# Reordering the last router chunks and the first expert groups across four engine queues

## The chip, the cores and the metric

The kernel runs on one core of a Trainium2 chip. The metric is the device time of one launch in microseconds (us). Before the change it is 581.43 us, the median of three runs (581.13 to 582.55). Each engine (TensorE or PE for matmuls, VectorE or DVE, ScalarE or ACT, GpSimd or POOL, SyncE or SP for transfers) works through its own queue of instructions in the order in which the program issues them, and semaphores tie the queues together.

## The reference

The input is x, 2 batches of 2048 tokens with 256 features, in float32. Two blocks follow each other:

```
x = x + attn(layernorm(x))     # linear attention with decay, 4 heads of 64, plus its own residual
x = x + ffn(layernorm(x))      # 8 experts, the best 2 of each token
```

The attention block computes v = n @ W_write.T, scans over the tokens with a state of 64 x 64 per head that decays by sigmoid(decay), reads it with the token's own vector, scales by exp(log_alpha) and returns n + reads @ W_read.T. The expert block:

```
probs = softmax(n @ gate_w.T)             # 8 experts
topk_probs, topk_idx = top_k(probs, 2)
h = gelu(n @ w1[expert] + b1[expert])     # 256 -> 1024
y = h @ w2[expert] + b2[expert]           # 1024 -> 256
out = sum over the two experts of y * prob
```

## The kernel before, in words

**Stage one** goes over 16 chunks (NCH) of 128 tokens of both batches. A chunk passes the attention, then the router, in a software pipeline: step n works on chunk n in its first parts and on chunk n-5 in its last. For chunk m the router part is, in order of dependence:

- PE `project(m)` (L1284, matmul L1294), DVE `residual(m)` (L830), `residual_stats(m)` (L836), `residual_moments(m)` (L844), then a scale and shift on POOL.
- ACT `normalise(m)` (L584) writes the normalised rows, PE `turn_normed(m)` (L1275) transposes them, ACT `normed_transposed(m)` (L563) copies them out, PE `score_experts(m)` (L1298) makes the logits, DVE `logits(m)` (L852) copies them.
- DVE `largest(m)` (L777) finds the two best experts and the shifted logits, ACT `exponential(m)` (L579) takes their exponential, DVE `choose(m)` (L790) makes a mask and `weigh_gates(m)` (L800) the sums.
- PE `rank(m)` (L1309) counts places with the mask, DVE `place(m)` (L807) makes slots and gates, POOL scatters the rows into a table in DRAM, sorted by expert (L501).

**Stage two** works on 46 tiles (NT) of rows of one expert each: a wide tile has 256 rows and four groups, a half tile 128 rows and two groups; the first four tiles (0 to 3) are wide. There are 142 groups (NG). For tile i: SP loads its rows, DVE `turn(i)` (L1096) transposes them, ACT `high_tile(i)` (L570) and DVE `low_tile(i)` (L1103) split them into a high and a low f16 part, DVE `prepare(i)` (L1079) fetches bias and gates of the tile's expert. For group g: PE does the first layer (L1474), ACT `gelu(g)` (L711, instruction L724), DVE `split(g)` (L1111, L1114 and L1116) makes high and low parts, and PE does the second layer (L1489, L1491). `pair(f, z)` on PE (L1453) interleaves the first layer of group f with the second of group z = f-3. DVE `finish(i)` (L1119) and ACT `scale(i)` (L728) end a tile, and POOL adds its rows to the output (L523).

The waits that tie them: the first layer of group f waits for gelu(f-2), since two buffers hold its result; at the first group of a tile it waits for low_tile. The second layer of group z waits for split(z). gelu of a tile's first group waits for prepare. Gelu and the exponential need different function tables on ScalarE, and a change of function brings an instruction ACT_TABLE_LOAD.

**The seam.** The router work of chunks 13, 14 and 15 (NCH-3 to NCH-1) is not done when stage one's loop ends, while tiles 0 to 3 can already start, from counts taken over the first eleven chunks (`early`, L981). The later tiles need a table over all chunks, made on DVE in five blocks: `count_wide` (L1013), `table_wide` (L1020), `count_half` (L1041), `table_half` (L1048), `place_half` (L1062). The rest of the router work, the first groups of stage two and these blocks are interleaved by an order that is written out by hand, once on each queue: ACT L735 to L754, DVE L1215 to L1264, PE L1496 to L1516. From the point where the hand-written order ends a loop over g goes on.

Of the kernel before, what the change touches and what calls it, by code (L numbers as in the profile page):

```python
# [37 lines left out]
NCH = T // P  # L38
# [26 lines left out]
NG = GROUP[NT]  # L65
# [42 lines left out]
def build(nc, x, w_write, w_read, decay, log_alpha, gate_w, experts, b1, b2, const, out):  # L108
    with ExitStack() as ctx:
# [422 lines left out]
        def _(a):  # L532
# [30 lines left out]
            def normed_transposed(m):  # L563

                reached(a, "mT_ps", m)
                reached(a, "logit_ps", m - 1)
                a.activation(xmT.rearrange("p b k t -> p (b k t)"), ps_mT.rearrange("p b k t -> p (b k t)"),
                             ACT.Copy).then_inc(S["mT_done"], 1)

            def high_tile(i):  # L570

                came(a, "turned_done", i)
                came(a, "h_ps", GROUP[max(i - 1, 0)] - 1)
                n = rows_of(i)
                a.activation(turned[:, i % 2, 0, :, 0:n].rearrange("p k (g t) -> p k g t", t=SQ),  # L575
                             tileT[:, 0:KD * n].rearrange("p (g k t) -> p k g t", k=KD, t=SQ),
                             ACT.Copy).then_inc(S2["thi_done"], 1)

            def exponential(m):  # L579

                reached(a, "shifted_done", m)
                a.activation(shifted, shifted, ACT.Exp).then_inc(S["exp_done"], 1)

            def normalise(m):  # L584

                reached(a, "shift2_done", m)
                if m < 2:

                    a.wait_ge(setup_dve, 14)
                scattered(a, m - ROWS)  # L590
                for b in range(B):
                    last = a.activation(row[:, m % ROWS, b, 0:D], res_of(m)[:, b], ACT.Identity, scale=rs2[:, b:b + 1],
                                        bias=shift2[:, b:b + 1])
                last.then_inc(S["xm_done"], 1)
# [116 lines left out]
            def gelu(g):  # L711
                i = GROUP_TILE[g]
                came(a, "h_ps", g)
                if g == GROUP[i]:
                    came(a, "prep_done", i)
                if g == 0:
                    reached(a, "read_ps", NCH - 1)
                    reached(a, "state_ps", NCH - 2)
                came(a, "split_done", g - 2)
                n = rows_of(i)  # L720
                per = 2 * TILE // n
                for m in range(per):
                    mm = per * (g - GROUP[i]) + m
                    last = a.activation(act[:, g % 2, m * n:(m + 1) * n], ps_h[:, g % 2, m * n:(m + 1) * n],  # L724
                                        ACT.Gelu_apprx_tanh, scale=1.0 / WSCALE, bias=b1_cur[:, i % 2, mm:mm + 1])
                last.then_inc(S2["act_done"], 1)

            def scale(i):  # L728

                for u in units(i):  # L730
                    came(a, "ybias_done", u)
                    a.activation(yout[:, u % 4], yout[:, u % 4], ACT.Copy,  # L732
                                 scale=gate_cur[:, u % 8:u % 8 + 1]).then_inc(S2["yout_done"], 1)

            exponential(NCH - 3)  # L735
            gelu(0)
            normed_transposed(NCH - 2)
            gelu(1)
            high_tile(1)
            gelu(2)  # L740
            normalise(NCH - 1)
            exponential(NCH - 2)
            gelu(3)
            normed_transposed(NCH - 1)
            gelu(4)
            exponential(NCH - 1)
            for g in range(5, NG + 3):
                if g < NG:
                    gelu(g)
                if g + 3 in STARTS:  # L750
                    high_tile(STARTS[g + 3])
                i = GROUP_TILE[g - 3]
                if g - 3 == GROUP[i + 1] - 1:
                    scale(i)  # L754

        @block.vector
        def _(v):
# [19 lines left out]
            def largest(m):  # L777

                reached(v, "logit_done", m)
                for b in range(B):  # L780
                    last = v.max(top[:, b], logit[:, b])
                last.then_inc(S["top_done"], 1)
                reached(v, "top_done", m)
                v.tensor_tensor(shifted, logit, top[:, :, 0:1].to_broadcast([P, B, E]),
                                ALU.subtract).then_inc(S["shifted_done"], 1)
                for b in range(B):
                    last = v.max_index(top_at[:, b], top[:, b], logit[:, b])
                last.then_inc(S["top_at_done"], 1)

            def choose(m):  # L790

                reached(v, "top_at_done", m)
                v.tensor_tensor(pick[:], const_of("experts").unsqueeze(1).unsqueeze(1).to_broadcast([P, B, 2, E]),
                                top_at[:, :, 0:2].unsqueeze(3).to_broadcast([P, B, 2, E]),
                                ALU.is_equal).then_inc(S["pick_done"], 1)
                reached(v, "pick_done", m)
                reached(v, "rank_ps", m - 1)
                v.tensor_tensor(mask[:], pick[:, :, 0], pick[:, :, 1], ALU.add).then_inc(S["mask_done"], 1)

            def weigh_gates(m):  # L800

                reached(v, "exp_done", m)
                v.tensor_reduce(esum, shifted, AX.X, ALU.add).then_inc(S["esum_done"], 1)
                reached(v, "mask_done", m)
                v.tensor_tensor(masked, shifted, mask[:], ALU.mult).then_inc(S["masked_done"], 1)
# [207 lines left out]
            def count_wide():  # L1013

                reached(v, "base_done", NCH - 1)
                link(v.tensor_tensor(spare, base[:], firsts, ALU.subtract))
                link(v.tensor_scalar(spare, spare, float(1 - TILE), None, ALU.add))
                count_tiles(spare, "step", TOK // TILE)
# [77 lines left out]
            def turn(i):  # L1096

                v.wait_ge(rows_ld[i % 2], 16 * NQ * (i // 2 + 1))
                came(v, "tlo_done", i - 1)
                w = slice(0, KD * rows_of(i))  # L1100
                v.transpose(tileT[:, w], tile_rows[:, i % 2, w]).then_inc(S2["turned_done"], 1)  # L1101
# [111 lines left out]
            chunk_queries(1)  # L1213
            stage_one(step, 3)
            m = NCH - 3  # L1215
            turn(1)
            largest(m)
            choose(m)
            prepare(0)
            weigh_gates(m)  # L1220
            residual(NCH - 1)
            residual_stats(NCH - 1)
            residual_moments(NCH - 1)
            split(0)
            place(m)
            low_tile(1)
            logits(m + 1)
            largest(m + 1)
            choose(m + 1)
            split(1)  # L1230
            weigh_gates(m + 1)
            prepare(1)
            split(2)
            place(m + 1)
            split(3)
            logits(m + 2)
            largest(m + 2)
            choose(m + 2)
            split(4)
            turn(2)  # L1240
            weigh_gates(m + 2)
            place(m + 2)
            for g in range(5, NG + 3):
                i = GROUP_TILE[g - 3]
                if g - 3 == GROUP[i + 1] - 1:
                    finish(i)
                if g < NG:
                    split(g)
                if g + 4 in STARTS:
                    turn(STARTS[g + 4])  # L1250
                if g + 3 in STARTS:
                    low_tile(STARTS[g + 3])
                if g + 2 in STARTS:
                    prepare(STARTS[g + 2])
                if g == 5:
                    count_wide()
                if g == 6:
                    table_wide()
                if g == 8:
                    count_half()  # L1260
                if g == 9:
                    table_half()
                if g == 10:
                    place_half()  # L1264

        @block.tensor
        def _(pe):
# [228 lines left out]
            pair(0, None)  # L1496
            turn_normed(NCH - 2)
            project(NCH - 1)
            pair(1, None)
            rank(NCH - 3)  # L1500
            score_experts(NCH - 2)
            pair(2, None)
            pair(3, 0)
            rank(NCH - 2)
            turn_normed(NCH - 1)
            pair(4, 1)
            score_experts(NCH - 1)
            pair(5, 2)
            rank(NCH - 1)
            for g in range(6, NG + 3):  # L1510
                i = GROUP_TILE[min(g, NG - 1)]
                if g < NG and (i + 1) % NE == 0 and i + 1 < NT and g == GROUP[i + 1] - 1:
                    if i + 1 == NE:
                        pe.wait_ge(half_done, 1)
                    load_experts(i + 1)
                pair(g if g < NG else None, g - 3)  # L1516
# [32 lines left out]
```

## Time and profile before

| what | value |
|---|---|
| median of 3 runs | 581.43 us (581.13 to 582.55) |
| the profiled execution, its own time | 581.43 us |
| its span | 579.6 us |
| PE busy | 530.9 us, 92% |
| DVE busy | 444.3 us, 77% |
| ACT busy | 333.6 us, 58% |
| POOL busy | 245.1 us, 42% |

The span is the time between the first and the last instruction of the profiled execution; the time of a run is 1.8 us longer. Busy time is what an engine spends inside instructions. Stage two starts at 182.84 us with pair 0. In a row of the timeline the bracket at the end gives how long the engine stood idle before the instruction and who released it.

### The profile page before, as it was taken

The numbers are of one execution on the slowest core, as the hardware profiler recorded it, in microseconds if no ns is written. First come the engines' busy times: TensorE is split into PE (matmuls) and PEld (weight loads), VectorE is DVE, ScalarE is ACT, GpSimd is POOL, SyncE is SP. The second block draws the span as 40 slices with busy tenths as digits, with TensorE's granted clock in tenths as the row PEclk, the third lists the DMA queues.
The fourth block names the chain that finished last, engine by engine and source line by source line (L and its number), as shares of the span: only waits on it lengthen the run. The fifth ranks groups of instructions, "written<-read, shape, count | busy, mean of one in ns | idle before, by whom it ended". The sixth has DMA issues, their size and how long they took to land. (4 is left out here: it accounts for less than half of the span.)

```text
span 579.6 us, 17385 instructions
## 1 busy us (share of the span) xinstructions
PE 530.9 (92%) x5182; PEld 417.3 (72%) x5182; DVE 444.3 (77%) x1314; ACT 333.6 (58%) x827; POOL 245.1 (42%) x305
## 2 busy tenths in 40 slices
PE   6777888999989998999999999999999999999990
PEld 5666666787868765777777777777777777777760
DVE  5879788999986999778778777777777677777760
ACT  5788777898955834455555545444545445555530
POOL 3334876788865752333233322233333233323233
PEclk7999898999999999999999999999999999999996
DMA  4568866666523542544444334444443344333432
GB/s 123 190 204 293 265 194 185 213 212 236 195 76 119 137 94 39 84 67 71 67 69 65 64 60 68 74 75 76 75 76 66 69 68 70 65 61 63 68 46 27
DMA packets 85142, 63.31 MB, mean 109 GB/s; under 512 B 54208, under 2 KB 77376, under 8 KB 85056
## 3 DMA queue, kind: packets, MB, share of 16 engines
q1 hardware_dynamic: 71472, 44.21, 30.0%
q0 software_dynamic: 13296, 18.00, 16.9%
q8 instruction: 48, 0.79, 0.6%
q14 instruction: 38, 0.31, 0.2%
q10 hardware_dynamic: 288, 0.00, 0.0%
HBM read 37.56 MB, written 24.62 MB: 107 GB/s over the span
## 5 line engine op out<-in xcount | busy, mean ns | idle before, releaser
L1474 PE MATMUL psum<-arena,weights 128*128 128x256 f16 (+1 forms) x2208 | 278.4, 248 | 2.8 <-ACT arena L724 2.3
L1474 PEld LDWEIGHTS psum<-arena,weights 128*128 x2208 | 187.5, 98 | 79.8 <-issue 3.8
L523 POOL DMA_INDIRECT out<-arena,tile_in x71 | 113.2, 1594 | 251.9 <-ACT arena L732 161.8
L1489 PE MATMUL psum<-weights,arena 128*128 x568 | 214.6, 379 | 1.4 <-DVE arena L1116 1.4
L724 ACT ACTIVATE arena<-psum,b_cur 128x256 f32<-128x256 f32 (+1 forms) x368 | 131.9, 424 | 138.4 <-PE psum L1474 131.3
L1491 PE MATMUL psum<-weights,arena 128*128 x568 | 154.8, 273 | 0.0
L1116 DVE TENSOR_TENSOR arena<-arena 128x512 f16<-128x512 f32 x142 | 98.3, 692 | 4.9
L1114 DVE CAST arena<-arena 128x512 f16<-128x512 f32 x142 | 64.3, 453 | 33.9 <-ACT arena L724 33.2
L501 POOL DMA_INDIRECT sent_rows<-arena,tiny x64 | 68.8, 1075 | 26.6 <-issue 21.3
L1489 PEld LDWEIGHTS psum<-weights,arena 128*128 128x128 f16 x568 | 55.6, 98 | 7.8 <-issue 2.0
L1491 PEld LDWEIGHTS psum<-weights,arena 128*128 128x128 f16 x568 | 55.6, 98 | 4.5
L732 ACT ACTIVATE arena<-arena,gate_cur 128x256 f32<-128x256 f32 x71 | 33.5, 504 | 32.9 <-DVE arena L1129 32.9
L1124 DVE SCALAR_TENSOR_TENSOR arena<-psum,arena 128x256 f32<-128x256 f32 x71 | 27.8, 421 | 22.4 <-PE psum L1491 22.3
L1294 PE MATMUL psum<-wrT,arena 128*128 128x256 f32 x128 | 35.8, 428 | 10.0 <-ACT arena L633 10.0
L764 DVE SCALAR_TENSOR_TENSOR weights<-weights 128x1024 f16<-128x1024 f32 x32 | 38.9, 1217 | 7.1 <-ACT weights L560 7.1
L1101 DVE STREAM_TRANSPOSE tileT<-arena 128x512 f32<-128x512 f32 (+1 forms) x46 | 26.9, 585 | 22.2 <-DMA arena<-sent_rows 22.1
L560 ACT ACTIVATE weights<-weights 128x1024 f16<-128x1024 f32 x32 | 34.2, 1069 | 12.4 <-DVE weights L764 12.4
L1294 PEld LDWEIGHTS psum<-wrT,arena 128*128 128x128 f32 x128 | 25.4, 209 | 16.7 <-ACT arena L633 13.3
L575 ACT ACTIVATE arena<-tileT 128x512 f16<-128x512 f32 (+1 forms) x46 | 24.5, 533 | 15.4 <-DVE tileT L1101 15.2
L1129 DVE SCALAR_TENSOR_TENSOR arena<-psum,arena 128x256 f32<-128x256 f32 x71 | 27.6, 418 | 0.7
L1108 DVE TENSOR_TENSOR arena<-tileT,arena 128x512 f16<-128x512 f32 (+1 forms) x46 | 25.9, 563 | 0.0
L1358 PE MATMUL psum<-ww,arena 128*128 128x256 f16 x192 | 23.9, 275 | 1.6 <-DVE arena L887 1.4
(164 smaller groups left out, 610.9 us busy)
## 6 DMA issues: line engine op xcount, KB each, us to landing
weights<-in_experts SPq DMA_DIRECT2D x32, 512.0 KB, 4.9
arena<-sent_rows SPq DMA_DIRECT2D x100, 64.0 KB
arena<-in_b SPq DMA_DIRECT2D x46, 128.0 KB, 3.1
out<-arena SPq DMA_DIRECT2D x17, 256.0 KB, 5.7
arena<-in_x SPq DMA_DIRECT2D x16, 256.0 KB, 3.1
arena<-sent_rows SPq DMA_DIRECT2D x84, 32.0 KB
sent_rows<-pad SPq DMA_DIRECT2D x8, 265.0 KB, 4.7
tile_in<-sent_rows SPq DMA_DIRECT2D x71, 4.5 KB, 2.7
```

Source lines behind the costliest of these rows:

```text
L501: pool.indirect_dma_start(out=sent, out_offset=bass.IndirectOffsetOnAxis(ap=at_bk, axis=0), in_=row[:, m % ROWS, b, :], in_offset=None).th ...
L523: pool.indirect_dma_start(out=out, out_offset=bass.IndirectOffsetOnAxis(ap=at_u, axis=0), in_=yout[:, u % 4], in_offset=None, compute_op=A ...
L560: a.activation(halves[:, j * 2 * PIECE:j * 2 * PIECE + PIECE], weights[:, (j + 1) * PIECE:(j + 2) * PIECE], ACT.Copy, scale=WSCALE).then_i ...
L724: last = a.activation(act[:, g % 2, m * n:(m + 1) * n], ps_h[:, g % 2, m * n:(m + 1) * n], ACT.Gelu_apprx_tanh, scale=1.0 / WSCALE, bias=b ...
L732: a.activation(yout[:, u % 4], yout[:, u % 4], ACT.Copy, scale=gate_cur[:, u % 8:u % 8 + 1]).then_inc(S2["yout_done"], 1)
L764: v.scalar_tensor_tensor(out=halves[:, j * 2 * PIECE + PIECE:(j + 1) * 2 * PIECE], in0=weights[:, (j + 1) * PIECE:(j + 2) * PIECE], scalar ...
L1114: v.tensor_copy(h_hi[:, g % 4], act[:, g % 2]).then_inc(S2["hhi_done"], 1)
L1116: v.tensor_tensor(h_lo[:, g % 4], act[:, g % 2], h_hi[:, g % 4], ALU.subtract).then_inc(S2["split_done"], 1)
L1294: last = pe.matmul(ps_proj[:, b], readsT[:, s, b, k, 0:P], wrT[:, k], start=(k == 0), stop=(k == KD - 1))
L1474: last = pe.matmul(ps_h[:, f % 2, mm * n:(mm + 1) * n], w1_of(e_of[i], k, lo, per * (f - GROUP[i]) + mm), turned[:, i % 2, part, k, 0:n], ...
L1489: pe.matmul(to, h_hi[:, z % 4, at], w2_of(e_of[t], m), start=(m == 0), stop=(m == MF - 1), skip_group_check=True)
L1491: last = pe.matmul(to[:, 0], h_lo[:, z % 4, at], w2_of(e_of[t], m)[:, 0], start=False, stop=(m == MF - 1), skip_group_check=True)
```

## The change

The functions stay as they are; only the order in which three engines' queues call them around the seam is changed, and where the five table blocks stand.

- ACT: normed_transposed(14) comes first, then both exponentials 13 and 14, then gelu(0); normalise(15) comes before gelu(1), normed_transposed(15) before gelu(2), exponential(15) before gelu(3).
- DVE: the residual work of chunk 15 comes first; turn(1), prepare(0), split(0), low_tile(1), split(1), prepare(1) and split(2) come later among the router's steps. The loop starts at g = 3 instead of 5, and the table blocks stand at g = 3, 4, 6, 7, 8 instead of 5, 6, 8, 9, 10.
- PE: score_experts(14) and rank(13) come before pair(1), rank(14) before pair(2), turn_normed(15) before pair(3, 0), score_experts(15) before pair(4, 1), rank(15) before pair(5, 2).

```diff
@@ ScalarE
+            normed_transposed(NCH - 2)
             exponential(NCH - 3)
+            exponential(NCH - 2)
             gelu(0)
-            normed_transposed(NCH - 2)
+            normalise(NCH - 1)
             gelu(1)
             high_tile(1)
+            normed_transposed(NCH - 1)
             gelu(2)
-            normalise(NCH - 1)
-            exponential(NCH - 2)
-            gelu(3)
-            normed_transposed(NCH - 1)
-            gelu(4)
             exponential(NCH - 1)
-            for g in range(5, NG + 3):
+            for g in range(3, NG + 3):
@@ VectorE
             m = NCH - 3
-            turn(1)
-            largest(m)
-            choose(m)
-            prepare(0)
-            weigh_gates(m)
             residual(NCH - 1)
             residual_stats(NCH - 1)
             residual_moments(NCH - 1)
-            split(0)
+            largest(m)
+            choose(m)
+            weigh_gates(m)
             place(m)
-            low_tile(1)
             logits(m + 1)
             largest(m + 1)
             choose(m + 1)
-            split(1)
+            prepare(0)
             weigh_gates(m + 1)
-            prepare(1)
-            split(2)
             place(m + 1)
-            split(3)
+            split(0)
+            turn(1)
             logits(m + 2)
             largest(m + 2)
             choose(m + 2)
-            split(4)
-            turn(2)
+            split(1)
+            low_tile(1)
             weigh_gates(m + 2)
             place(m + 2)
-            for g in range(5, NG + 3):
+            prepare(1)
+            split(2)
+            for g in range(3, NG + 3):
...
-                if g == 5:
+                if g == 3:
                     count_wide()
+                if g == 4:
+                    table_wide()
                 if g == 6:
-                    table_wide()
+                    count_half()
+                if g == 7:
+                    table_half()
                 if g == 8:
-                    count_half()
-                if g == 9:
-                    table_half()
-                if g == 10:
                     place_half()
@@ TensorE
             pair(0, None)
             turn_normed(NCH - 2)
             project(NCH - 1)
+            score_experts(NCH - 2)
+            rank(NCH - 3)
             pair(1, None)
-            rank(NCH - 3)
-            score_experts(NCH - 2)
+            rank(NCH - 2)
             pair(2, None)
+            turn_normed(NCH - 1)
             pair(3, 0)
-            rank(NCH - 2)
-            turn_normed(NCH - 1)
+            score_experts(NCH - 1)
             pair(4, 1)
-            score_experts(NCH - 1)
-            pair(5, 2)
             rank(NCH - 1)
-            for g in range(6, NG + 3):
+            for g in range(5, NG + 3):
```

## Rows read from the trace of the kernel before

**Rows 1.** Busy time by stretch: length, then each engine (instructions), PEclk, DMA share, GB/s.
```profile
10.00:20.00 10.00, 7.99 (x82) 6.62 (x84) 8.99 (x27) 7.45 (x22) 1.67 (x6) 0.73 0.62 206
200.00:230.00 30.00, 26.22 (x198) 18.82 (x197) 28.24 (x95) 11.81 (x28) 12.98 (x11) 1.00 0.37 73
230.00:560.00 330.00, 330.00 (x3024) 253.42 (x3023) 244.41 (x565) 166.60 (x439) 102.01 (x64) 1.00 0.43 69
```

**Rows 2.** Timeline of PE, instructions with idle time before: start us, us, [idle <-releaser].
```profile
9.86 2.32 PE L1331 MATMUL psum<-consts,arena 128*128 128x128 f32 x8 [4.02 <-DVE arena L1162]
...
211.70 0.39 PE L1489 MATMUL psum<-weights,arena 128*128 x1 [0.98 <-DVE arena L1116]
...
221.93 0.50 PE L1474 MATMUL psum<-arena,weights 128*128 128x256 f16 x3 [2.29 <-ACT arena L724]
```

**Rows 3.** Timeline of PE, first instructions of pairs 0, 2, 6, 10, 12, 15.
```profile
182.84 1.48 PE L1474 MATMUL psum<-arena,weights 128*128 128x256 f16 x12 [0.39 <-issue]
184.15 0.60 PE L1281 MATMUL psum<-consts,arena 128*128 128x128 f32 x4
184.59 1.89 PE L1294 MATMUL psum<-wrT,arena 128*128 128x256 f32 x8
...
188.63 1.80 PE L1474 MATMUL psum<-arena,weights 128*128 128x256 f16 x15
...
199.80 0.49 PE L1474 MATMUL psum<-arena,weights 128*128 128x256 f16 x3
...
210.23 0.49 PE L1474 MATMUL psum<-arena,weights 128*128 128x256 f16 x3
...
216.85 0.50 PE L1474 MATMUL psum<-arena,weights 128*128 128x256 f16 x3
...
227.75 0.49 PE L1474 MATMUL psum<-arena,weights 128*128 128x256 f16 x3
```

**Rows 4.** Timeline of ACT around gelu 0 and normalise 15.
```profile
184.56 1.28 ACT L724 ACT_TABLE_LOAD   x1 [1.30 <-issue]
185.85 0.84 ACT L724 ACTIVATE arena<-psum,b_cur 128x256 f32<-128x256 f32 x2
...
190.86 1.09 ACT L592 ACTIVATE arena<-arena,tiny 128x256 f32<-128x256 f32 x2
191.97 1.28 ACT L582 ACT_TABLE_LOAD   x1
```

**Rows 5.** Timeline of DVE, 182 to 192 us: the router's steps and split 0.
```profile
182.09 0.20 DVE L781 MAX8 tiny<-tiny 128x8 f32<-128x8 f32 x2
...
183.05 0.17 DVE L798 TENSOR_TENSOR mask<-pick 128x16 bf16<-128x16 f32 x1
...
184.20 0.29 DVE L1089 COPY gate_cur<-tile_in 128x1 f32 x2
...
186.52 0.69 DVE L834 TENSOR_TENSOR arena<-psum,arena 128x512 f32<-128x512 f32 x1 [1.87 <-PE psum L1294]
...
188.27 0.39 DVE L1114 CAST arena<-arena 128x512 f16<-128x512 f32 x1
...
189.31 0.17 DVE L811 TENSOR_TENSOR tiny<-psum,base 128x16 f32<-128x16 f32 x1
...
189.93 0.68 DVE L1108 TENSOR_TENSOR arena<-tileT,arena 128x512 f16<-128x512 f32 x1
190.53 0.17 DVE L856 COPY tiny<-psum 128x16 f32<-128x16 f32 x1
...
191.72 0.17 DVE L798 TENSOR_TENSOR mask<-pick 128x16 bf16<-128x16 f32 x1
```

**Rows 6.** Count_wide to split 11 by stretch, then DVE's finish, turn 3.
```profile
202.81:224.02 21.21, 17.85 (x135) 12.70 (x134) 19.59 (x71) 7.52 (x18) 9.64 (x9) 1.00 0.36 72
...
204.40 0.76 DVE L1124 SCALAR_TENSOR_TENSOR arena<-psum,arena 128x256 f32<-128x256 f32 x2
...
212.54 0.70 DVE L1101 STREAM_TRANSPOSE tileT<-arena 128x512 f32<-128x512 f32 x1
```

## The prediction

> **What bounds the kernel now.** I read the busy time by stretch first [rows 1]. From 230 to 560 us TensorE is busy 330.00 of 330.00 us at a granted clock of 1.00: once the expert stage runs, nothing else counts. Every microsecond by which a pair of matmul groups is late at 230 us is a microsecond at the end, and nothing later can win it back. From 200 to 230 us TensorE is busy 26.22 us and VectorE 28.24 of 30. So the change can act only in the seam between the stages, and there VectorE is the fuller engine. The idle times of TensorE in the seam [rows 2] name it: 0.98 us before L1489 waiting for DVE L1116 and 2.29 us before L1474 waiting for ACT L724. All that the seam has to give back is about 3 us after 210 us, plus small ones. A first measure of the yardstick [rows 3]: pairs 6 to 9 start at 199.80 and the next at 210.23, so a full pair takes 2.61 us; a pair of first-layer groups alone takes 1.31 us (182.84 to 184.15).
>
> **The removal: two table loads.** ScalarE's order is now exponential 14 before gelu 0, and exponential 15 between gelu 2 and gelu 3. Function changes fall from five to three, 1.28 us each [rows 4], 2.57 us of ScalarE. It is worth that only where ScalarE is what TensorE waits for.
>
> The load at L582 starts 0.02 us after the activation before it ends (190.86 + 1.09 to 191.97) [rows 4], so this row gives 1.28 us a switch. The Trainium skill (ScalarE: Activation LUTs, What ACT_TABLE_LOAD costs) adds a drain and gives about 2.66 us for a switch; by it two fewer would be 5.3 us instead of 2.6. The trace does not agree at this switch, and gelu 0's load begins 0.07 us after the prepare it waits for, so no drain follows the wait either. By either figure the sum below is the same, since gelu 0's own load stays.
>
> **The move that costs: gelu 0 behind chunk 14's logits.** TensorE's pair 2 needs gelu 0 (two buffers of the first layer's result). I walk the new orders with old durations.
> - VectorE now does residual 15 first. It waits for L1294 as before and starts at 186.52; statistics and moments end about 188.3, where split 0 started [rows 5]. The two things that filled its wait, turn 1 and largest/choose 13, now come after or much later.
> - largest and choose of 13: 182.09 to 183.05+0.17, 1.13 us, so 189.4. rank 13 on TensorE, 0.3 us with its signal, and the place block (189.31 to 189.93, 0.62 us): logits 14 starts at 190.4. From logits to the mask takes 190.53 to 191.72+0.17, 1.36 us: 191.8. Exponential 14 is hidden behind choose.
> - prepare 0 follows: from the mask's end 183.22 to 184.20+0.29, 1.27 us (its value load shows as issue): 193.05. Gelu 0's table load began 0.07 us after that; load 1.28, gelu 0.84: done at 195.25. Pair 2 starts about 195.4 and not 188.63 [rows 3]: **+6.8 us**. TensorE has done pair 1 by 190.9 and has only rank 14 to fill 4.5 us.
> - ScalarE: normalise 15 (1.0) and gelu 1 (0.84) end 197.0. TensorE: pair 2, turn_normed 15 (0.44 as at 184.15), then pair 3 at 197.15 to 199.76; score_experts 15 ends 200.8. It now stands ahead of pair 4 on TensorE.
> - VectorE did place 14, split 0 and turn 1 by 196.9 and stands at logits 15 until 200.85, with split 1 and low_tile 1 queued behind choose 15. Logits to choose 1.28, split 1.04 (188.27 to 189.31), low_tile 0.68 [rows 5, 6]: 203.85. Pair 4 needs low_tile 1: 203.95. TensorE is idle some 3.1 us.
> - rank 15 stands behind pair 4: 203.95 + 2.61 + 0.3 = 206.9. place 15 (0.62) waits for it, prepare 1 is behind that, and split 2 behind both. Prepare costs between its bare copies, about 0.4 (0.29 for the two gates in [rows 5] and one more copy), and 1.27; the row of prepare 0 has both a value load and a cold queue, so I take the middle, 0.8: split 2 at 208.3, split 3 at 209.35, count_wide at 210.4. Pair 5 stands 2.5 us for split 2.
>
> **The tables two groups earlier.** From here VectorE is full, so I sum its own work up to low_tile 3, which pair 12 needs. Before, from the start of count_wide (202.81) to split 11 (224.02) it ran 21.21 us [rows 6] with all five table blocks, splits 6 to 10, two finishes, two prepares, one turn and one low_tile. New, from count_wide to low_tile 3: the five blocks, splits 4 to 9, one finish, one prepare, two turns, two low_tiles. The difference is +1.04 (split) +0.70 (turn) +0.68 (low_tile) -1.52 (finish, two lines of two instructions of 0.76 a line) -0.4 (prepare, its bare copies) = +0.5 us. So low_tile 3 ends at 210.4 + 21.7 = 232.1 and pair 12 starts at 232.25, against 216.85 [rows 3]: +15.4 us. What TensorE waits inside this stretch lies under that wait.
>
> **What comes back.** Before, pairs 12 to 14 took 216.85 to 227.75, 10.90 us for 7.83 of work. With the tables done, I find 0.34 us of waiting left (gelu 11 behind scale 1): 10.90 - 8.17 = 2.7 us back. Net +12.7 us. No transfer comes late by this walk: chunk 15's rows can be scattered from 207.5, when place 15 is done, and tile 4, the first to need them, is turned after low_tile 3, some 25 us later; four scatters and a load lie between. After the seam all is the old order, shifted. The sum is made on the profiled execution, 581.43 us (span 579.6 and 1.8 around it), which is also the median: 594.1 us.
>
> **The clock.** At 9.86 TensorE had stood 4.02 us [rows 2], and 10 to 20 us has a granted clock of 0.73 [rows 1], a part of it at 1.2 instead of 2.4 GHz; after the 2.29 us before 221.93 the clock stayed at 1.00 (200 to 230 us). The new idle times are 4.5, 3.1 and 2.5 us. A fall behind the first lies partly in the idle itself and slows pairs 2 and 3, which are on the path. The bounds are 0 and 0.27 x 10 = 2.7 us, what the 10 to 20 row lacks. I take 1.2, a little under the middle, since part of a slow stretch lies in the pause itself: 594.1 + 1.2 = 595.3, said as **595 us**. The Trainium skill (TensorE: Matmul & The Clock Gate, Part 1: The HAM clock gate) says idleness throttles TensorE to half clock until it has been busy again; by this rule the 3.1 us pause costs as well, and with a second 1.2 us an estimate by it is 596.5. It speaks against this change; the row of 2.29 us shows that not every pause costs.
>
> **The rivals.**
> - *Only the first wait counts* (0.12): VectorE uses the waits better than my walk says, and the later stalls of before vanish. Pair 2's 6.8 us less about 3.7 us (0.98, 2.29 and 0.4): 584.5, from 583 up to 591. For it: 28.24 of 30 leaves hardly a pause, so VectorE work done earlier would count fully. Against: the queue holds nothing it could do there, since split 1 stands behind logits 15.
> - *The clock falls at every pause* (0.10): three falls at up to 2.7 us each, of which VectorE's later full stretch can hide the third: 594.1 + 5.4 = 599.5, from 598 to 603. For it: the row at 10 to 20 us. Against: the 2.29 us pause.
> - *Faster* (0.03): the two table loads and the earlier tables decide. If gelu 0 were done before TensorE ends pair 1 (190.9, the point from which this decides), no pause would open, and the 3.7 us of old stalls would go: 577.7 us. For it: ScalarE does lose 2.57 us, and VectorE's blocks are what the old stalls waited on. Against: gelu 0 must be 4.3 us earlier than the chain residual 15, rank 13, logits 14, prepare 0 allows.
> - *Nothing moves* (0.02): the wait for gelu 0 and the saved stalls cancel, 581.4. It needs half of the 6.8 us gone.
>
> **How the numbers follow.** The forecast's own case (0.73) runs from 592 to 598: the walk with no clock loss, with 1.5 us taken off for prepare and small overlaps, to the full 2.7 with a little more. With parts of the first two rivals the range is 588 to 600. A measurement of this kernel tells 0.3%, 1.7 us, from no change; faster 0.03, same 0.02, slower 0.95.
>
> **What would show it.** In the new profile: three table loads from 183 us on; gelu 0's load at about 193 instead of 184.56; idle TensorE of some 4.5 us before pair 2 waiting for ACT L724, of some 3 us before pair 4 waiting for DVE L1108, of 2.5 us before the second-layer matmul of pair 5 waiting for DVE L1116; VectorE idle about 3.8 us before L856 waiting for L1305. Pair 12 about 15 us later than 216.85, no idle TensorE afterwards, its last matmul near 577. The forecast is wrong if gelu 0 comes before 190.9, or if VectorE has idle time between count_wide and low_tile 3.

## The result and the profile after

The changed kernel takes 599.27 us (median of four timed runs, 596.05 to 601.26) against 581.38 us beside it. With the profiled execution and eight further ones there are thirteen, from 596.05 to 601.26, and their median is 597.95. The ratio, taken over all thirteen, is 1.029, 95% interval 1.026 to 1.032: slower by 2.9%, some 17 us. In one of the kernels further below, the one of before with dummies in stage one, four of twelve executions took over 1.5% longer than its fastest; they are left out of its ratio. The profiled execution took 599.09 us with a span of 597.3 us, 17.7 us more than the 579.6 us before.

Where it went is seen by stretch, in the same columns as [rows 1]: length, PE, PEld, DVE, ACT and POOL busy with their instructions, granted clock, DMA share, GB/s.

```profile
190.00:200.00 10.00, 5.39 (x34) 3.77 (x35) 6.14 (x43) 4.89 (x10) 6.75 (x11) 0.60 0.52 136
200.00:210.00 10.00, 6.78 (x43) 4.99 (x42) 3.03 (x15) 4.95 (x8) 2.95 (x4) 0.84 0.33 83
210.00:220.00 10.00, 7.44 (x39) 4.55 (x38) 6.39 (x23) 1.40 (x4) 4.11 (x4) 0.71 0.14 49
220.00:230.00 10.00, 10.00 (x78) 7.44 (x76) 9.24 (x33) 4.11 (x10) 2.93 (x2) 1.00 0.18 38
230.00:240.00 10.00, 7.70 (x59) 5.29 (x57) 9.37 (x31) 3.45 (x9) 0.28 (x1) 1.00 0.23 37
240.00:560.00 320.00, 320.00 (x2912) 245.31 (x2911) 238.62 (x554) 161.92 (x425) 98.27 (x63) 1.00 0.44 70
```

From 240 us on TensorE is full, as in [rows 1]. The loss lies between 189 and 220 us: TensorE and VectorE both have holes, and the granted clock is below 1.00 in all three tens from 190 us. It was 1.00 there before, from 200 us on by [rows 1] and in the ten us ahead of that by this row of the kernel before:

```profile
190.00:200.00 10.00, 9.72 (x83) 7.48 (x82) 8.78 (x42) 9.75 (x16) 7.51 (x10) 1.00 0.60 147
```

TensorE's timeline: its idle times over 0.35 us from pair 0 on, the row of pair 1 (191.44) and the first row of pair 15 (245.75).

```profile
184.71 1.48 PE L1469 MATMUL psum<-arena,weights 128*128 128x256 f16 x12 [0.40 <-issue]
191.33 0.18 PE L1313 MATMUL psum<-mask,before 128*128 128x16 bf16 x1 [2.18 <-DVE mask L796]
191.44 2.39 PE L1469 MATMUL psum<-arena,weights 128*128 128x256 f16 x12
197.21 2.74 PE L1469 MATMUL psum<-arena,weights 128*128 128x256 f16 x12 [3.28 <-ACT arena L724]
208.16 0.50 PE L1469 MATMUL psum<-arena,weights 128*128 128x256 f16 x3 [3.22 <-DVE arena L1106]
215.61 0.41 PE L1484 MATMUL psum<-weights,arena 128*128 x1 [2.56 <-DVE arena L1114]
233.81 0.39 PE L1484 MATMUL psum<-weights,arena 128*128 x1 [0.69 <-DVE arena L1114]
237.87 0.50 PE L1469 MATMUL psum<-arena,weights 128*128 128x256 f16 x3 [1.60 <-DVE arena L1106]
245.75 0.49 PE L1469 MATMUL psum<-arena,weights 128*128 128x256 f16 x3
```

The two old pauses of [rows 2] after 210 us are gone; two shorter ones (0.69 and 1.60 us) stand at the end of the seam. Four longer ones stand ahead of them: before rank 13, before pair 2, before pair 4 and inside pair 5. Two rows also show the clock at work: pair 1 takes 2.39 us (191.44) and pair 2 takes 2.74 (197.21), where pair 0 takes 1.48 with the same twelve matmuls. So the clock was low in pair 1 already, behind the pause before rank 13 and ahead of the one before pair 2.

On VectorE the same seam reads so (start, length, idle before it and releaser); the row of ACT is the table load of gelu 0, at 184.56 in [rows 4]:

```profile
188.39 0.69 DVE L832 TENSOR_TENSOR arena<-psum,arena 128x512 f32<-128x512 f32 x1 [5.17 <-PE psum L1289]
...
192.23 0.17 DVE L854 COPY tiny<-psum 128x16 f32<-128x16 f32 x1
...
194.93 1.28 ACT L724 ACT_TABLE_LOAD   x1 [1.80 <-DVE gate_cur L1087]
...
204.98 0.17 DVE L854 COPY tiny<-psum 128x16 f32<-128x16 f32 x1 [6.11 <-PE psum L1300]
...
212.74 0.17 DVE L809 TENSOR_TENSOR tiny<-psum,base 128x16 f32<-128x16 f32 x1 [4.56 <-PE psum L1316]
...
216.44 0.16 DVE L1014 TENSOR_TENSOR tab<-base,tab 128x8 f32<-128x8 f32 x1
...
237.04 0.68 DVE L1106 TENSOR_TENSOR arena<-tileT,arena 128x512 f16<-128x512 f32 x1
```

VectorE stands 5.17 us before residual 15 ([rows 5] has 1.87 there), 6.11 before logits 15 and 4.56 before place 15. Then, from count_wide (216.44) to low_tile 3 (237.04 + 0.68), it runs 21.3 us almost without a break.

A measure that I use from here on is the **span after pair 0**: the span less the start of pair 0. It is 579.6 - 182.84 = 396.8 us before and 597.3 - 184.71 = 412.6 us after. In these two executions the seam thus costs 15.8 us, and 1.9 of the 17.7 us lie ahead of pair 0, in stage one, whose order is the same in both.

### The profile page after: what moved, and what is told of

Same layout as the page of the kernel before. It is cut to its first block and busy times, and to the rows that moved or that the text cites. A ratio compares the mean times of both kernels' runs of the same rounds, so it can differ in the third digit from the quotient of the medians.

```text
span 597.3 us, 17383 instructions
## 1 busy us (share of the span) xinstructions
PE 540.0 (90%) x5182; PEld 421.7 (71%) x5182; DVE 443.7 (74%) x1314; ACT 331.2 (55%) x825; POOL 240.8 (40%) x305
## 5 line engine op out<-in xcount | busy, mean ns | idle before, releaser
L1469 PE MATMUL psum<-arena,weights 128*128 128x256 f16 (+1 forms) x2208 | 283.2, 251 | 8.5 <-DVE arena L1106 4.8
L523 POOL DMA_INDIRECT out<-arena,tile_in x71 | 111.5, 1570 | 260.2 <-ACT arena L732 165.1
L1289 PE MATMUL psum<-wrT,arena 128*128 128x256 f32 x128 | 37.0, 440 | 9.9 <-ACT arena L633 9.9
L1353 PE MATMUL psum<-ww,arena 128*128 128x256 f16 x192 | 25.1, 283 | 1.5 <-DVE arena L885 1.3
```

Of the source, the lines that this page charges most:

```text
L523: pool.indirect_dma_start(out=out, out_offset=bass.IndirectOffsetOnAxis(ap=at_u, axis=0), in_=yout[:, u % 4], in_offset=None, compute_op=A ...
L1289: last = pe.matmul(ps_proj[:, b], readsT[:, s, b, k, 0:P], wrT[:, k], start=(k == 0), stop=(k == KD - 1))
L1469: last = pe.matmul(ps_h[:, f % 2, mm * n:(mm + 1) * n], w1_of(e_of[i], k, lo, per * (f - GROUP[i]) + mm), turned[:, i % 2, part, k, 0:n], ...
```

## The experiments

All times below are medians. The ratios are to the kernel before timed on the same chip (582.9 us beside the first four, 583.1 and 582.6 us beside the later ones); they are taken over the executions and so differ a little from the quotient of two medians. Profiled executions scatter too, so the span after pair 0 is compared and not the span. Each kernel has one such profile. Three pairs of kernels in this document have the same order of work after pair 0, but for two hidden table loads in one of them, and show how far the measure itself scatters: 396.8 and 397.7 us, 394.5 and 394.8, 412.6 and 412.0. A difference under 1 us in it says nothing.

**The low clock.** Dummy matmuls in three of TensorE's pauses in the changed kernel:

```diff
             score_experts(NCH - 2)
+            keep_warm(32)
             rank(NCH - 3)
             pair(1, None)
             rank(NCH - 2)
+            keep_warm(48)
             pair(2, None)
...
             score_experts(NCH - 1)
+            keep_warm(44)
             pair(4, 1)
```

> The changed kernel with dummy matmuls (32, 48 and 44 of 128x128 bf16, about 1.8, 2.7 and 2.5 us at full clock) in TensorE's pauses before rank 13, pair 2 and pair 4; nothing else differs. Theory A (the pauses cost twice: once as waiting, once as a lower granted clock on the path behind them): the granted clock from 190 to 220 us returns to about 1.00 where the changed kernel has 0.60, 0.84 and 0.71 by tens, pair 4 comes 2 to 2.5 us earlier after pair 0 and pair 15 3 to 4 us earlier after pair 0, time about 594.5 us against 598. Rival B (the low clock lies under waits that last anyway): pair 15 moves by under 1 us, time 598.

593.41 us, ratio 1.019 (1.015 to 1.022). Its stretches and TensorE's idle rows:

```profile
190.00:200.00 10.00, 8.67 (x102) 7.39 (x100) 4.20 (x26) 7.17 (x13) 7.13 (x8) 1.00 0.62 138
200.00:210.00 10.00, 6.69 (x80) 5.41 (x80) 5.94 (x28) 3.02 (x6) 2.88 (x4) 1.00 0.23 60
210.00:220.00 10.00, 10.00 (x66) 6.93 (x64) 9.31 (x33) 3.17 (x8) 2.38 (x3) 0.83 0.12 42
```

```profile
182.53 1.48 PE L1469 MATMUL psum<-arena,weights 128*128 128x256 f16 x12 [0.39 <-issue]
195.02 1.48 PE L1469 MATMUL psum<-arena,weights 128*128 128x256 f16 x12 [0.60 <-ACT arena L724]
203.56 0.50 PE L1469 MATMUL psum<-arena,weights 128*128 128x256 f16 x3 [0.75 <-DVE arena L1106]
231.60 0.50 PE L1469 MATMUL psum<-arena,weights 128*128 128x256 f16 x3 [1.60 <-DVE arena L1106]
```

The clock is 1.00 up to 210 us. Pair 2 starts 12.49 us after pair 0, as in the changed kernel (12.50): the dummies took nothing. It now runs in 1.48 us instead of 2.74. Pair 4 starts 21.03 us after pair 0 instead of 23.45, pair 12 49.07 instead of 53.16. Span after pair 0: 408.6 us. The low clock therefore costs 4.0 us of the 15.8, on top of the waiting. Theory A held, but for one stretch: from 210 to 220 us, behind the 2.56 us pause that got no dummies, the clock is 0.83. There VectorE is full, and the wait for it before pair 12 is 1.60 us in both kernels. B falls.

**The queue behind logits 15.** On VectorE of the changed kernel:

```diff
             turn(1)
+            split(1)
+            low_tile(1)
             logits(m + 2)
             largest(m + 2)
             choose(m + 2)
-            split(1)
-            low_tile(1)
```

> The changed kernel with split 1 and low_tile 1 put ahead of logits 15 on VectorE, and nothing else. Theory (queue order): the 3.22 us wait of TensorE before pair 4 goes, and place 15 starts about 3 us earlier after pair 0; the rest of the seam follows, about 3 us less, perhaps 1 more by a better clock: 594 to 595 us. Rival (VectorE's sum of work behind rank 15 sets the end, with place 15 tied to something else): the wait before pair 4 goes but pair 12 moves by under 1 us: 597.5.

594.76 us, ratio 1.019 (1.015 to 1.024); span after pair 0 594.1 - 186.38 = 407.7 us, 4.9 less. Pair 4 now follows score_experts 15 without a wait:

```profile
206.34 0.49 PE L1469 MATMUL psum<-arena,weights 128*128 128x256 f16 x3
```

The next wait is 0.53 us before pair 5, for a gelu, and pair 12 starts 48.0 us after pair 0. The theory held, somewhat beyond its size, and the rows say why: the 3.22 us wait is gone, and pair 4 takes 2.61 us from its start to rank 15 (206.34 to 208.95) where it took 4.30 at the low clock (208.16 to 212.46). That is 3.2 us of waiting and 1.7 us of the clock.

**The queue behind place 15.** In addition:

```diff
             choose(m + 2)
+            prepare(1)
+            split(2)
             weigh_gates(m + 2)
             place(m + 2)
-            prepare(1)
-            split(2)
```

> As the kernel with split 1 and low_tile 1 ahead of logits 15, and also prepare 1 and split 2 ahead of weigh_gates 15 and place 15. Theory: the 2.56 us wait of TensorE inside pair 5 goes, 1.9 us of VectorE's work moves into the 4.56 us in which it waited for rank 15, and the full stretch of VectorE up to low_tile 3 starts 1.9 us earlier: about 592.5 us. Rival (TensorE, not VectorE, bounds the stretch from 215 to 238): 2.56 us less and no further wait before pairs 5 to 11.

592.66 us, ratio 1.017 (1.012 to 1.022); span after pair 0 406.0 us, 1.7 less. TensorE's idle rows from pair 2 on:

```profile
196.90 2.23 PE L1469 MATMUL psum<-arena,weights 128*128 128x256 f16 x12 [2.95 <-ACT arena L724]
207.13 0.50 PE L1469 MATMUL psum<-arena,weights 128*128 128x256 f16 x3 [0.53 <-ACT arena L724]
217.64 0.56 PE L1469 MATMUL psum<-arena,weights 128*128 128x256 f16 x3 [2.12 <-DVE arena L1106]
230.94 0.50 PE L1469 MATMUL psum<-arena,weights 128*128 128x256 f16 x3 [1.01 <-DVE arena L1106]
```

The wait inside pair 5 is down to 0.2 us, but the wait of pair 8 for low_tile 2 (217.64) is 2.12 us where it was 1.29: the rival, by which no wait would be left, falls. VectorE is the bound from there, as the walk had it.

**Filling the first hole of VectorE.** In addition largest, choose and weigh_gates of chunk 13 ahead of residual 15:

```diff
+            largest(m)
+            choose(m)
+            weigh_gates(m)
             residual(NCH - 1)
             residual_stats(NCH - 1)
             residual_moments(NCH - 1)
-            largest(m)
-            choose(m)
-            weigh_gates(m)
             place(m)
```

> As the last, and also largest, choose and weigh_gates of chunk 13 ahead of residual 15 on VectorE, where it stood idle for 5.17 us. Theory: logits 14 come 1.2 us earlier, so gelu 0 and pair 2 are 1.2 us earlier after pair 0 (about 11.3 us instead of 12.5): about 591.3 us. What is left against the kernel before is then gelu 0 behind exponential 14. Rival (gelu 0 waits on something else than this chain): pair 2 stays at 12.5 us after pair 0.

590.99 us, ratio 1.013 (1.009 to 1.018). Pair 2 starts 10.98 us after pair 0, 1.5 earlier, so the chain is the one named. But the span after pair 0 is 405.8 us, only 0.2 less in the profile: a miss in size there, while the median of the timed runs is 1.7 us lower, with ranges that overlap (590.1 to 591.7, and 590.7 to 594.5). In the profile pair 2 takes 2.74 us where it took 2.23, and the clock from 190 to 200 us is 0.71. To see whether the clock ate the gain, the same kernel with 16 dummies before rank 13 and 48 before pair 2:

> The changed kernel with VectorE's three re-orderings (largest 13 first, split 1 and low_tile 1 before logits 15, prepare 1 and split 2 before place 15) and dummy matmuls in the two pauses left, before rank 13 and pair 2. Theory (what remains is only gelu 0 behind exponential 14): granted clock 1.00 from 190 to 230 us, span after pair 0 about 403 us against 405.8 without the dummies and 396.8 of the kernel before; time about 588.5. Rival: the clock no longer costs once the second pause is gone, 590.5.

589.36 us, ratio 1.013 (1.010 to 1.016); pair 0 at 182.64, span after pair 0 403.4 us. The clock is 1.00 from 180 to 210 us, and 0.83 from 210 to 220, where 1.00 was expected. Its waits up to pair 5:

```profile
190.15 0.18 PE L1313 MATMUL psum<-mask,before 128*128 128x16 bf16 x1 [0.75 <-DVE mask L796]
193.70 1.48 PE L1469 MATMUL psum<-arena,weights 128*128 128x256 f16 x12 [0.59 <-ACT arena L724]
202.26 0.50 PE L1469 MATMUL psum<-arena,weights 128*128 128x256 f16 x3 [0.52 <-ACT arena L724]
```

With the clock held, the same order is 2.4 us shorter than without. What is left, 6.6 us over the 396.8 of before, is pair 2 at 11.06 us after pair 0 instead of 5.79 (5.3 us of it) and, by the same rows, waits in VectorE's full stretch. The time itself, 589.36 against 590.99, is within the scatter of both; the difference rests on the two profiles.

**One part alone, in the kernel before.** VectorE takes residual 15 first and nothing else is changed:

```diff
+            residual(NCH - 1)
+            residual_stats(NCH - 1)
+            residual_moments(NCH - 1)
             turn(1)
             largest(m)
             choose(m)
             prepare(0)
             weigh_gates(m)
-            residual(NCH - 1)
-            residual_stats(NCH - 1)
-            residual_moments(NCH - 1)
             split(0)
```

> The kernel before with one part of the change alone: on VectorE residual 15 with its statistics and moments first, then turn 1, largest and choose 13, prepare 0. Gelu 0 then ends near 10.2 us after pair 0 starts instead of 3.8, by the walk of the old durations, and pair 2 starts 10.2 instead of 5.8 us after pair 0. Theory (a wait of TensorE at the head of stage two is not won back, and the clock adds to it): 4.5 to 6.5 us more than the kernel before measured beside it. Rival (the old pauses at 210 to 226 us absorb it): 1 to 2 us more.

592.33 us, ratio 1.014 (1.010 to 1.018); span after pair 0 590.5 - 184.47 = 406.0 us, 9.2 more than before. That is more than the theory or its rival gave. TensorE's timeline names what I had left out:

```profile
191.69 0.19 PE L1318 MATMUL psum<-mask,before 128*128 128x16 bf16 x1 [2.26 <-DVE mask L798]
195.64 1.66 PE L1305 MATMUL psum<-gateT,arena 128*128 128x8 f32 x7 [3.69 <-ACT arena L567]
232.09 0.50 PE L1474 MATMUL psum<-arena,weights 128*128 128x256 f16 x3 [2.29 <-ACT arena L724]
```

score_experts 14 waits for normed_transposed 14 (L567), which stands behind the late gelu 0 on ScalarE and keeps pair 2 back until 12.9 us after pair 0; and the clock from 190 to 200 us is 0.58. The old pause of 2.29 us (232.09) is whole; the two small ones beside it (0.98 and 0.42 in the kernel before) have shrunk to 0.67 and 0.20, so only about half a microsecond was absorbed. The next kernel moves normed_transposed 14 ahead:

```diff
+            normed_transposed(NCH - 2)
             exponential(NCH - 3)
             gelu(0)
-            normed_transposed(NCH - 2)
             gelu(1)
```

> The kernel before with residual 15 first on VectorE and, unlike the earlier run, normed_transposed 14 ahead of exponential 13 and gelu 0 on ScalarE. In the earlier run score_experts 14 waited 3.69 us for normed_transposed 14 behind gelu 0. Theory: that wait goes, pair 2 starts at gelu 0's end, 10.8 us after pair 0 instead of about 12.6, and the span after pair 0 is 404 us instead of 406.0; what is left above 396.8 is gelu 0's lateness and the clock. Rival (VectorE is the bound whatever TensorE waits for): 406.

589.08 us, ratio 1.011 (1.008 to 1.014); the wait of 3.69 us is gone:

```profile
186.38 1.48 PE L1474 MATMUL psum<-arena,weights 128*128 128x256 f16 x12 [0.39 <-issue]
193.60 0.19 PE L1318 MATMUL psum<-mask,before 128*128 128x16 bf16 x1 [2.25 <-DVE mask L798]
197.15 3.29 PE L1474 MATMUL psum<-arena,weights 128*128 128x256 f16 x15 [1.57 <-ACT arena L724]
```

Pair 2 starts 10.77 us after pair 0 and the span after pair 0 is 402.6 us. So a gelu 0 that makes pair 2 start 5.0 us late costs 5.8 us at the end, a part of it by the clock, which is 0.67 from 190 to 200 us.

**The table blocks.** The changed kernel with them at g = 5, 6, 8, 9, 10 again:

> The changed kernel with the five table blocks back at g = 5, 6, 8, 9, 10. Theory (VectorE's sum of work up to group 11 is the same wherever the blocks stand): pair 12 comes about 4 us earlier after pair 0 than the 53.2 us of the changed kernel, since low_tile 3 no longer stands behind table_half and place_half, but waits of some 3 us come back behind it, and the end moves by -1 to +0.5 us: 597 to 598.5. So moving the blocks alone is worth about nothing. Rival (the blocks' new places cost the 4 us): 594.

601.14 us (598.9 to 602.5), ratio 1.030 (1.026 to 1.034), which overlaps the changed kernel's; span after pair 0 598.4 - 184.63 = 413.8 us, 1.2 more. The old pair of waits is back at the end of the seam:

```profile
240.85 0.50 PE L1469 MATMUL psum<-arena,weights 128*128 128x256 f16 x3 [2.29 <-ACT arena L724]
244.39 0.39 PE L1484 MATMUL psum<-weights,arena 128*128 x1 [0.42 <-DVE arena L1114]
```

Theory and rival both miss: I had -1 to +0.5 us, and 594 us for the rival. The move of the blocks gains about 1.2 us in the profile, little more than its scatter. The median of the timed runs is 1.9 us above that of the changed kernel's four and 3.2 above that of its thirteen, and the ratios cannot tell the two kernels apart. Profile and times point the same way; the size stays open.

**The table loads.** The changed kernel with one more exponential between normed_transposed 15 and gelu 2, and so five loads as before:

```diff
             normed_transposed(NCH - 1)
+            a.activation(warm[:], gam[:, 0:1], ACT.Exp)
             gelu(2)
```

> The changed kernel with one more exponential, of one column into an unused tile, between normed_transposed 15 and gelu 2 on ScalarE: two more table loads in the seam, five as before the change. Theory (only gelu 0's load lies on the path): they fall into ScalarE's wait for chunk 15's logits, no change against the changed kernel, 598 us with its spread of 2.5. Rival (each change of function is on the path, or carries a drain): 2.6 to 5.3 us more, 600.5 to 603.

598.53 us, ratio 1.026 (1.023 to 1.030), span after pair 0 412.0 us: no change. TensorE's waits are the same to 0.02 us but for the one before pair 2 (2.95 for 3.28 us), and pair 2 starts 12.51 us after pair 0, in the changed kernel 12.50. ScalarE's timeline:

```profile
199.20 1.28 ACT L743 ACT_TABLE_LOAD   x1
200.50 0.20 ACT L743 ACTIVATE warm<-gam 128x1 f32<-128x1 f32 x1
200.70 1.28 ACT L724 ACT_TABLE_LOAD   x1
202.00 0.84 ACT L724 ACTIVATE arena<-psum,b_cur 128x256 f32<-128x256 f32 x2
```

Load, exponential, load and gelu follow without a hole: 1.28 us a switch, as in [rows 4], and all of it hidden: ScalarE would have waited for chunk 15's scores in that time.

**A version that beats both.** [rows 2] has gelu 11 late by 2.29 us. It stands behind scale 1, which waits for finish 1, and that is queued behind table_half. In the kernel before:

```diff
-                if g == 9:
+                if g == 10:
                     table_half()
-                if g == 10:
+                if g == 11:
                     place_half()
```

> The kernel before with table_half at g = 10 (behind finish 1) instead of 9 and place_half at g = 11 instead of 10. Theory: the 2.29 us wait before pair 13 (gelu 11 behind scale 1 behind finish 1 behind table_half) shrinks to about 0.4 us and a wait of 0.7 us comes at pair 15: about 2 us faster than the kernel before. Rival (VectorE is full up to 230 us, so the wait only moves): no change.

580.82 us beside 583.1 of the kernel before, ratio 0.995 (0.993 to 0.997), 0.5% faster; span after pair 0 578.6 - 184.07 = 394.5 us, 2.3 less. TensorE's waits after 205 us:

```profile
212.91 0.39 PE L1489 MATMUL psum<-weights,arena 128*128 x1 [0.96 <-DVE arena L1116]
218.18 0.50 PE L1474 MATMUL psum<-arena,weights 128*128 128x256 f16 x3 [0.21 <-DVE arena L1108]
224.52 0.39 PE L1489 MATMUL psum<-weights,arena 128*128 x1 [0.57 <-DVE arena L1116]
```

Moving two blocks *later*, past the finish that others wait for, gains 2.3 us, where moving all five earlier gained 1.2 in the changed kernel.

**Stage one's clock.** Pair 0 starts between 182.5 and 186.4 us in kernels with the same stage one. Dummy matmuls in the pauses of its steps 4 to 10, in the kernel before and in the last version:

```diff
+                if 4 <= n <= 10:
+                    reached(pe, "queries_done", n - 2)
+                    reached(pe, "xT_done", n - 2)
+                    reached(pe, "xcol_done", n - 3)
+                    for _ in range(20):
+                        pe.matmul(psum[:, 0, 0:P], ones16[:], ones16[:], start=True, stop=True)
                 if active(n, 1):
                     turn_chunk(n - 1)
```

> The kernel before with 20 dummy matmuls (128x128 bf16, about 1.1 us at full clock) in each of steps 4 to 10 of stage one, in TensorE's pause of some 1.5 us before the next chunk is turned. Theory (pair 0 starts between 182.5 and 186.4 us from execution to execution because stretches at the lower granted clock fall on TensorE's work in the first 100 us, whose clock is 0.87 to 0.91): the clock of the first 100 us rises, the scatter of the times shrinks, and pair 0 starts at or before 182 us: 1 to 3 us faster than the kernel before. Rival (stage one's first 100 us are bound by ScalarE, VectorE and the weight transfers): the clock rises and the time stays.

> The same dummy matmuls together with table_half at g = 10 and place_half at g = 11 in the kernel before. Both parts act in different stretches, so the gains add: the 2.3 us of the table blocks and the 1 to 3 us of the clock, 577 to 579 us where the kernel before has 581 to 583. Rival: only the table blocks count, 579 to 581.

The first gives 583.23 us as the median of all twelve executions and a ratio of 0.999 (0.996 to 1.002), with a scatter from 577.2 to 588.9, wider than that of the kernel before beside it (580.7 to 585.4). In its profile the clock from 50 to 100 us is 1.00 and pair 0 starts at 179.39, yet the time on average stays. The theory fell in its scatter and its mean. The second gives 578.99 us (575.4 to 582.3), ratio 0.994 (0.992 to 0.997): the time is at the edge of what was expected and of what the rival had, and the ratio is not to be told from that of the table blocks alone (0.995). What sets the scatter of stage one stays open, and with it the cause of the 1.9 us before pair 0 in the profile after.

The first profile shows one thing more. Behind the pause of 2.29 us that [rows 2] has too, TensorE runs slowly here: 0.85 us where the same three matmuls take 0.49 or 0.50.

```profile
218.46 0.50 PE L1480 MATMUL psum<-arena,weights 128*128 128x256 f16 x3 [2.29 <-ACT arena L724]
219.31 0.85 PE L1480 MATMUL psum<-arena,weights 128*128 128x256 f16 x3
```

The granted clock is 0.95 from 210 to 220 us and 0.88 from 220 to 230, and the span after pair 0 is 397.7 us, 0.9 more than before.

## Why the prediction was right, and where it was not

The range (588 to 600) held and so did the sign. The median of the four timed runs came out 4 us above the 595: outside the forecast's own case (592 to 598), and inside what the rival "the clock falls at every pause" was given (598 to 603). The median of all thirteen, 597.95, lies where the two meet. So the chain of waits was as forecast, and the clock was sized too small. The steps, with the 1.87 us by which pair 0 is later taken off the measured starts:

| step | predicted us | measured us |
|---|---|---|
| residual 15 | 186.52 | 186.52 |
| logits 14 | 190.4 | 190.36 |
| table load of gelu 0 | 193.1 | 193.06 |
| pair 2 | 195.4 | 195.34 |
| logits 15 | 200.85 | 203.11 |
| pair 4 | 203.95 | 206.29 |
| place 15 | 206.9 | 210.87 |
| count_wide | 210.4 | 214.57 |
| pair 12 | 232.25 | 236.00 |
| pair 15 | 240.45 | 243.88 |

- **The head of the chain**, up to pair 2, is right to 0.1 us, from the rows of old durations alone: same instructions, new queue order. Three table loads, pair 2 waiting for gelu, pair 4 for low_tile 1, pair 5 for split 2 all came as named. The experiments on each queue position bear out the causes one by one.
- **The clock is the term that was mis-sized.** From pair 2 to place 15 the walk falls behind by 4.0 us, all on TensorE's work, and the dummy matmuls give 4.0 us back. The sum had 1.2, bounded at 2.7 by a single stretch of ten; the term should have been 4.0. VectorE shows the same: it stands 6.11 us before logits 15, where 3.8 were named, since pair 2, turn_normed 15 and pair 3 ran slowly. Two things were wrong. The clock fell more than once, so that a bound from one fall is no bound for four pauses. And the list of new idle times (4.5, 3.1 and 2.5 us) leaves out the pause before rank 13, 2.18 us, in which TensorE waits for the mask of chunk 13. The walk's own times contain it, as rank 13 cannot start before the mask at 189.4 and pair 1 stands behind it until 190.9, but it was not charged to the clock. The rival had 5.4 us for this; the 4.0 lie between, nearer to it.
- **The Trainium skill** (TensorE: Matmul & The Clock Gate, Part 1: The HAM clock gate) says idleness throttles TensorE and activity frees it. I had let the row of 2.29 us weigh against it, and its estimate of 596.5 was nearer than mine. The rows at 191.44 and 197.21 and the 0.60 of 190 to 200 us side with it, and so does the return to 1.00 with dummies.
- **VectorE's full stretch** was put at 21.7 us and took 21.3. The part that comes back after pair 12 was put at 2.7 us and came to 3.0 (10.90 of [rows 3] against 7.88). These two took back 0.7 us of what the clock added.
- **The table loads** were put at nothing off the path. Two more of them cost nothing, and in the kernel before TensorE waits for ScalarE only 0.28 us between 190 and 200 us, where the two saved loads stood.
- **The table blocks** were put together with the rest; alone they gain about 1.2 us in the profile, so the other part of the change costs about 17.
- **The 1.9 us before pair 0** was in no step. Kernels with an untouched stage one show it too (184.07 us in the version that is faster), so it belongs to the execution and not to the change as far as these runs show. It is about half of the 4 us by which the time lies above the forecast; the rest is the clock, less what came back.
- The rival "only the first wait counts" (584.5) falls: that wait alone costs 5.8 us in the kernel before (402.6 against 396.8), but each router step that stood ahead of ready expert work (logits 15 ahead of split 1, place 15 ahead of split 2) added a wait of its own: putting the work ahead gave back 4.9 us (1.7 of them the clock) and 1.7 us.

## What to carry to other kernels

At a seam between two stages, let the queue that is full hold ready work ahead of every instruction that waits for another engine. Here the opposite, grouping the waiting steps together, saved two table loads that were hidden anyway and opened four pauses. Walk the new order with old durations, instruction by instruction: it gave the start of pair 2 to 0.1 us, and the long waits behind it by name. Then list every pause of TensorE that the walk opens, short ones too, and charge each also for the clock behind it. To gain, look for what a late finish is queued behind, and move that later rather than all bookkeeping earlier.

## What the runs showed of the hardware that was not expected

With pauses of 2.18 and 3.28 us the granted clock was 0.60 over 190 to 200 us, and pair 1, between the two, took 2.39 us instead of 1.48: the clock had fallen before the second pause. The single pause of 2.29 us before pair 13 is the same in several kernels, and its effect is not. The clock stayed at 1.00 in the kernel before ([rows 1, 2]). The ten us around it (230 to 240) show 0.83 in the kernel with residual 15 first alone, and in the kernel of before with dummies in stage one it is 0.95 and then 0.88. So a pause of that length can cost or not in the same order of instructions, and the one row of before was no ground to call it free. The low clock cost 4.0 us of the 15.8, and dummy matmuls in the pauses took that away without delaying the real ones by more than 0.1 us. The same trick in stage one raised the clock of 50 to 100 us to 1.00 and gained nothing on average.
